# A message tile of 16 x 23 x 4 instead of 64 x 23 in a four-layer graph network

### What is the reference?

```python
def _L0(features, src, dst, w, W, b):            # layer one
    ...
    h = features * d_out                          # rsqrt of the out degree
    m = h[src] * w[:, None]
    agg = jax.ops.segment_sum(m, dst, num_segments=n)
    h = agg * d_in
    return h @ W.T + b
def _L1(x, edge_index, edge_attr, W, b, eps):     # layer two
    msg = jax.nn.relu(x[src] + edge_attr)
    agg = jax.ops.segment_sum(msg, dst, num_segments=x.shape[0])
    h = (1.0 + eps) * x + agg
    return jax.nn.relu(h @ W.T + b)
def _L2(...):                                     # layer three
    ...
        mask = (edge_type == r).astype(jnp.float32)
        msg = src_feats @ rw * mask[:, None]      # rw: one of 32 relations
        out = out.at[target_idx].add(msg)
    ...
    return out / in_degree[:, None] + x @ self_weight + bias
def _L3(h, weight, norm, src, dst, rel_type):     # layer four, 16 relations
    transformed = jnp.einsum('nd,rdo->nro', h, weight)
    msg = transformed[src, rel_type] * norm
    return jax.nn.relu(jax.ops.segment_sum(msg, dst, num_segments=n_nodes))
x = _layernorm(x + _L0(...))
x = _layernorm(x + _L1(...))
x = _layernorm(x + _L2(...))
x = _layernorm(x + _L3(...))
```

### What was edited?

The message tile `msgT` becomes 16 groups x 23 slots x 4 features: four neighbouring features lie together, and a slot's next group is 92 elements further. The three scans over 22, 22 and 20 features become four scans over 16 features each, which read and write every fourth element. The staging of the row numbers `idx` moves from VectorE to ScalarE. Layer two takes 7 instead of 6 slots of a chunk by one-hot matmul, so its gathers fall from 17 to 16 per chunk; the buffers and semaphore counts of `pick`, `select` and `place` follow it, and an odd last slot has a `place` of its own. The diff, cut to its core:

```diff
@@ -52,10 +52,10 @@
...
     BANK = 512
-    KF = BANK // C
-    PICKS = 6
-    ALL_PICKS = [PICKS, PICKS, 2, 3]
-    NPP = PICKS // 2
+    Q = 4
+    GF = D // Q
+    ALL_PICKS = [6, 7, 2, 3]
+    PLACES = [-(-k // 2) for k in ALL_PICKS[:2]]
     CENTER = NPAD // 2
...
@@ -125,7 +125,7 @@
...
         masked = attr_mem[:, 0:R2 * D].rearrange("p (r f) -> p r f", f=D)
-        msgT = [sb(f"msgT{b}", [P, D, C]) for b in range(2)]
+        msgT = [sb(f"msgT{b}", [P, GF, C, Q]) for b in range(2)]
         run = [sb(f"run{b}", [P, C * D]) for b in range(2)]
...
@@ -212,11 +212,11 @@
...
 
-        keep = psB[:, 0:KF * C].rearrange("p (f t) -> p f t", t=C)
+        keep = psB[:, 0:GF * C].rearrange("p (g t) -> p g t", t=C)
         weights = psA[:, 0:SLOTS]
...
 
-        node_rows = psB[:, BANK:BANK + PICKS * P // 2].bitcast(fp16).rearrange("p (s e) -> p s e", e=P)
+        node_rows = psB[:, BANK:BANK + 8 * P // 2].bitcast(fp16).rearrange("p (s e) -> p s e", e=P)
 
...
@@ -241,6 +241,15 @@
...
             return psB[:, (h % 2) * 2 * BANK:(h % 2 + 1) * 2 * BANK]
+
+        def by_slot(tile):
+            return tile.rearrange("p g t q -> p t g q")
+
+        def slots_of(tile):
+            return tile.rearrange("p (t g q) -> p t g q", g=GF, q=Q)
+
+        def over_slots(v):
+            return v.unsqueeze(2).unsqueeze(3).broadcast_to([P, C, GF, Q])
 
...
@@ -550,7 +571,11 @@
...
                                same[:, bass.ds(trip * (2 * C) + b * C + 1, C - 1)]
-                               .unsqueeze(1).broadcast_to([P, KF, C - 1])).then_inc(s_keep, 1)
+                               .unsqueeze(1).broadcast_to([P, GF, C - 1])).then_inc(s_keep, 1)
+
+            def stage_rows(layer, trip, b):
+                nc.scalar.copy(idx[b][:, :], LAYER_ROWS[layer][
+                    :, bass.ds(trip * (2 * C) + (2 + b) * C, C)]).then_inc(s_idx[b], 1)
 
...
@@ -596,8 +621,9 @@
...
                             act.wait_ge(s_used[b], n + 1)
-                            nc.scalar.activation(msgT[b][:, :, :], msgT[b][:, :, :], ACT.Relu)\
+                            nc.scalar.activation(msgT[b][:, :, :, :], msgT[b][:, :, :, :], ACT.Relu)\
                                 .then_inc(s_relu[b], 1)
+                            stage_rows(layer, trip, b)
                             if next_chunk:
...
@@ -605,17 +631,18 @@
...
                                 act.wait_ge(s_put, rel_slots(layer, trip, b) + ALL_PICKS[layer])
-                            nc.scalar.copy(msgT[b][:, :, :].rearrange("p f t -> p t f"),
-                                           got[b][:, :].rearrange("p (t f) -> p t f", f=D)).then_inc(s_used[b], 1)
+                            nc.scalar.copy(by_slot(msgT[b][:, :, :, :]), slots_of(got[b][:, :])).then_inc(s_used[b], 1)
+                            stage_rows(layer, trip, b)
                         else:
                             spread(layer, trip, b)
+                            act.wait_ge(s_used[b], n + 1)
+                            stage_rows(layer, trip, b)
                         if layer > 1 and following(trip, b):
...
                             act.wait_ge(s_wr[b], n * 16)
-                        nc.scalar.copy(run[b][:, :].rearrange("p (t f) -> p f t", f=D),
-                                       msgT[b][:, :, :]).then_inc(s_run[b], 1)
+                        nc.scalar.copy(slots_of(run[b][:, :]), by_slot(msgT[b][:, :, :, :])).then_inc(s_run[b], 1)
                         if layer == 1 and next_chunk:
...
@@ -1056,26 +1083,28 @@
...
             def place(layer, trip, b, j):
-                n = pick_number(layer, trip, b)
-                v.wait_ge(s_mul, PICKS * n + 2 * j + 2)
-                at = (C - PICKS + 2 * j) * D
-                nc.vector.tensor_reduce(got[b][:, at:at + 2 * D].rearrange("p (s f) -> p s f", f=D),
-                                        picked(pair_number(layer, b, j)).rearrange("p s k f -> p s f k"),
+                K = ALL_PICKS[layer]
+                n = min(2, K - 2 * j)
+                v.wait_ge(s_mul, picks_before(layer, trip, b) + 2 * j + n)
+                at = (C - K + 2 * j) * D
+                nc.vector.tensor_reduce(got[b][:, at:at + n * D].rearrange("p (s f) -> p s f", f=D),
+                                        picked(pair_bank(layer, b, j))[:, 0:n].rearrange("p s k f -> p s f k"),
                                         AX.X, ALU.add).then_inc(s_filled, 1)
 
-            def select(layer, trip, b, slots):
-                n = pick_number(layer, trip, b)
-                if slots[0] == 0:
-                    v.wait_ge(s_rep, n + 1)
-                for i in slots:
-                    j, s = i // 2, i % 2
-                    if i >= HOTS or not (isinstance(n, int) and n == 0):
-                        v.wait_ge(s_mul, PICKS * n + i - HOTS + 1)
+            def select(layer, trip, b, of):
+                slots = picks_before(layer, trip, b)
+                if of[0] == 0:
+                    v.wait_ge(s_rep, pick_number(layer, trip, b) + 1)
+                for i in of:
+                    if some(slots + last_user(layer, i) + 1):
+                        v.wait_ge(s_mul, slots + last_user(layer, i) + 1)
                     nc.vector.tensor_tensor(
...
                         .broadcast_to([P, COLS, P]), ramp_src, ALU.is_equal).then_inc(s_sel, 1)
-                    if s == 1 and j:
-                        place(layer, trip, b, j - 1)
+                    if i % 2 and i > 1:
+                        place(layer, trip, b, i // 2 - 1)
+                if of[-1] == ALL_PICKS[layer] - 1 and ALL_PICKS[layer] % 2:
+                    place(layer, trip, b, PLACES[layer] - 2)
 
...
@@ -1129,50 +1158,47 @@
...
                         if layer < 2 and nxt and whole(trip, b):
-                            select(layer, *nxt, range(PICKS))
+                            select(layer, *nxt, range(ALL_PICKS[layer]))
                         if layer > 1 and nxt and whole(trip, b):
...
                         if layer < 2 and not whole(trip, b):
-                            place(layer, trip, b, NPP - 1)
-                            v.wait_ge(s_filled, NPP * (pick_number(layer, trip, b) + 1))
+                            place(layer, trip, b, PLACES[layer] - 1)
+                            v.wait_ge(s_filled, places_before(layer, trip, b) + PLACES[layer])
                         v.wait_ge(s_got[b], rows_in(layer, trip, b))
...
                             v.wait_ge(s_run[b], n)
-                        rows = got[b][:, :].rearrange("p (t f) -> p t f", f=D)
-                        msg = msgT[b][:, :, :].rearrange("p f t -> p t f")
+                        rows = slots_of(got[b][:, :])
+                        msg = by_slot(msgT[b][:, :, :, :])
                         if layer in (0, 3):
-                            nc.vector.tensor_tensor(msg, rows, weights[:, at].unsqueeze(2).broadcast_to([P, C, D]),
+                            nc.vector.tensor_tensor(msg, rows, over_slots(weights[:, at]),
                                                     ALU.mult).then_inc(s_used[b], 1)
...
                             v.wait_ge(s_aps, 2 * trip + b + 1)
-                            nc.vector.tensor_tensor(msg, rows, attr_ps.rearrange("p (t f) -> p t f", f=D),
-                                                    ALU.add).then_inc(s_used[b], 1)
-
-                        nc.vector.tensor_copy(idx[b][:, :], LAYER_ROWS[layer][
-                            :, bass.ds(trip * (2 * C) + (2 + b) * C, C)]).then_inc(s_idx[b], 1)
+                            nc.vector.tensor_tensor(msg, rows, slots_of(attr_ps), ALU.add).then_inc(s_used[b], 1)
+
                         if layer > 1 and nxt and not whole(trip, b):
...
                         if layer < 2 and nxt and not whole(trip, b):
-                            select(layer, *nxt, range(1, PICKS))
+                            select(layer, *nxt, range(1, ALL_PICKS[layer]))
                         if layer == 1:
...
                         nc.vector.scalar_tensor_tensor(
-                            msgT[b][:, :, 0], msgT[1 - b][:, :, C - 1], same[:, bass.ds(trip * (2 * C) + b * C, 1)],
-                            msgT[b][:, :, 0], ALU.mult, ALU.add).then_inc(s_mixed, 1)
+                            msgT[b][:, :, 0, :], msgT[1 - b][:, :, C - 1, :],
+                            same[:, bass.ds(trip * (2 * C) + b * C, 1)],
+                            msgT[b][:, :, 0, :], ALU.mult, ALU.add).then_inc(s_mixed, 1)
                         v.wait_ge(s_mixed, 2 * n + b + 1)
                         v.wait_ge(s_keep, 2 * n + b + 1)
-                        for f in range(0, D, KF):
-                            block_of = msgT[b][:, f:min(f + KF, D), :].rearrange("p f t -> p (f t)")
+                        for q in range(Q):
+                            lane = msgT[b][:, :, :, q].rearrange("p g t -> p (g t)")
                             last = nc.vector.tensor_tensor_scan(
```

(72 more changed lines are left out.)

### What does the profiler show before the change?

How to read it: one execution, slowest core, us unless ns; L and a number is a source line. 1 busy time by engine, 2 the same in 40 slices (tenths; PEclk the granted TensorE clock), 3 DMA queues, 4 the chain that set the end, 5 groups by cost and what they waited for, 6 DMA issues and landing times. The chain is left out here.

```text
span 3708.8 us, 58302 instructions
## 1 busy us (share of the span) xinstructions
PE 2352.1 (63%) x22671; PEld 1990.6 (54%) x22783; DVE 2991.9 (81%) x2634; ACT 831.9 (22%) x678; POOL 2579.1 (70%) x2698
## 2 busy tenths in 40 slices
PE   8578888887477777777645455554554555666652
PEld 8577778776466667665333333333433444444442
DVE  6789999997699999994377777777755988988895
ACT  0011111111132232224422222232331111111111
POOL 2577777776677777773377777777736777777775
PEclk9989998997698988887777777777777888888886
DMA  2112222222233343344412222212232212212221
GB/s 49 33 51 67 59 58 59 66 59 56 61 102 98 91 104 95 91 107 150 185 51 59 51 59 51 59 52 58 59 134 69 59 51 59 59 51 59 59 59 43
DMA packets 134728, 263.11 MB, mean 71 GB/s; under 512 B 62981, under 2 KB 62981, under 8 KB 131381
## 3 DMA queue, kind: packets, MB, share of 16 engines
q1 hardware_dynamic: 46182, 173.10, 13.2%
q0 software_dynamic: 85344, 87.56, 12.4%
q10 hardware_dynamic: 3149, 1.71, 0.2%
HBM read 117.40 MB, written 144.26 MB: 71 GB/s over the span
## 5 line engine op out<-in xcount | busy, mean ns | idle before, releaser
L498 POOL DMA_INDIRECT got<-table,idx x2567 | 2441.4, 951 | 949.2 <-issue 773.9
L617 ACT COPY run<-msgT 128x1472 f32<-128x1472 f32 x136 | 377.4, 2775 | 973.1 <-DVE msgT L1173 973.0
L1074 DVE TENSOR_TENSOR ytiles<-psB,ytiles 128x3200 bf16<-128x3200 f16 x264 | 478.8, 1814 | 6.8 <-PE psB L730 1.7
L730 PE MATMUL psB<-hist_mem,ytiles 128*128 128x192 bf16 x3300 | 349.8, 272 | 208.9 <-DVE ytiles L1074 208.9
L835 PE MATMUL psA<-ytiles,hist_mem 128*128 128x128 bf16 x6600 | 456.3, 239 | 30.9 <-DVE ytiles L1090 30.9
L835 PEld LDWEIGHTS psA<-ytiles,hist_mem 128*128 128x128 bf16 x6600 | 445.7, 109 | 47.4 <-DVE ytiles L1090 31.4
L1173 DVE TENSOR_TENSOR_SCAN msgT<-psB,msgT 128x506 f32<-128x506 f32 (+1 forms) x408 | 451.3, 1161 | 4.8
L730 PEld LDWEIGHTS psB<-hist_mem,ytiles 128*128 128x128 bf16 x3300 | 313.6, 109 | 230.6 <-DVE ytiles L1074 200.4
L1122 DVE TENSOR_REDUCE got<-attr_mem 128x64 f32<-128x1024 f32 (+1 forms) x165 | 430.1, 2607 | 5.7
L807 PE MATMUL psB<-ident_h,src_c 128*128 128x128 f16 x165 | 30.8, 282 | 594.5 <-DVE ytiles L1090 396.6
L730 PE MATMUL psB<-parts,ytiles 128*128 128x192 bf16 x3300 | 349.5, 272 | 88.2 <-DVE ytiles L1074 88.2
(11 more groups left out here) (196 smaller groups left out, 3152.0 us busy)
## 6 DMA issues: line engine op xcount, KB each, us to landing
running_sums<-run SPq DMA_DIRECT2D x136, 736.0 KB
got<-table,idx POOLq DMA_INDIRECT x2567
table<-ytiles SPq DMA_DIRECT2D x25, 1024.0 KB, 3.9
attr_mem<-in_edge_attr_dram SPq DMA_DIRECT2D x68, 368.0 KB
table<-ytiles SPq DMA_DIRECT2D x25, 512.0 KB, 2.7
ends_sum<-running_sums,end_i POOLq DMA_INDIRECT x100, 2.5
table<-side SPq DMA_DIRECT2D x5, 160.0 KB, 2.2
table<-feats SPq DMA_DIRECT2D x5, 160.0 KB, 2.0
```

The source lines that it names most:

```text
L498: nc.gpsimd.indirect_dma_start(out=got[b][:, s * D:(s + 1) * D], out_offset=None, in_=tables[layer], in_offset=bass.IndirectOffsetOnAxis(a ...
L617: nc.scalar.copy(run[b][:, :].rearrange("p (t f) -> p f t", f=D), msgT[b][:, :, :]).then_inc(s_run[b], 1)
L730: last = nc.tensor.matmul(picked(pair_number(layer, b, j))[:, s, :, :].rearrange("p k f -> p (k f)"), hot_src[i % HOTS][:, c, :], table_pa ...
L1074: nc.vector.tensor_tensor(hot_src[i % HOTS], node_rows[:, i, :].unsqueeze(1) .broadcast_to([P, COLS, P]), ramp_src, ALU.is_equal).then_inc ...
```

### How long did it take before?

| | before |
|---|---|
| median of 3 runs | 3706.88 us (3705.62 to 3708.99) |
| span of the profiled execution | 3708.8 us |
| VectorE busy | 2991.9 us (81%), 2634 instructions |
| GpSimd busy | 2579.1 us (70%), 2698 instructions |
| TensorE busy | 2352.1 us (63%), 22671 instructions |
| ScalarE busy | 831.9 us (22%), 678 instructions |

### Faster or slower?

New time over old: 1.0196, so slower.

The changed kernel takes 3779.28 us (median of 4 runs, 3776.13 to 3785.19) against 3707.35 us (the kernel before, median of 4 runs): a ratio of 1.0196, 95% interval 1.0182 to 1.0210. It is slower by 72 us. The profiled execution took 3785.19 us, its span is 3783.2 us, 74.4 us above the span before.

A forecast was written before the change was run, and what follows sets the result against it. It took VectorE to bound layer one and GpSimd's gathers the other three. Gains of 36 us in layer one, 20 in layer two and 12 at layer ends sum to 68, giving 3639 us; predicted 3640, range 3614 to 3702.

The forecast's parts named there:

- it stays near 19.4 busy, about 20.6 with its waits for matmuls: Layer two, VectorE per chunk: an added 1.81 us select offsets 1.8 us saved in the multiply; layer gain 20 us.
- about 22.4 us per chunk falls to GpSimd's 21.2: Layer one: VectorE sets the pace until the cheaper multiply leaves it to GpSimd's gathers; 33 x 1.1 = 36 us gained.
- about 1.9 us when four neighbours are written together: Message step's multiply of 1472 elements: falls from 3.68 us to about 1.9, 1.8 us less per chunk.
- four strided ones to take the same: VectorE's scans: four strided scans take the 3.32 us in all of the earlier scans.
- the strongest way to the other side: Strided scans cost 1.9 us more per chunk; layer two loses 43 us, total about 3750 us; chance of slower overall 0.16.
- 4 x 3 = 12 us: Ends of the four layers: exposed last multiply saves 1.8 us and copy of the sums perhaps 1.3 each.

### Why was the prediction wrong?

I forecast 3640 us (3614 to 3702) and a gain of 68 us; the kernel became 72 us slower. The main cause is an instruction order that the seventh pick of layer two brings. For each picked slot VectorE builds a one-hot (a select), TensorE multiplies it with the table (a pick), and VectorE adds the result into the gathered rows, for two slots at a time (a `place`). VectorE issues the `place` of the fifth and sixth slot right behind its seventh select and ahead of carry and scan. TensorE, with `i == K - 2`, waits for that seventh select and replicates the next chunk's source numbers before it runs the sixth pick, which the `place` needs. VectorE therefore stands 3.3 us for TensorE in every chunk, some 69 us over the 21 chunks between 1100 and 1600 us. Together with a shorter wait for an earlier pick that is 82.8 us, 3.9 us per chunk, where the kernel before waited 0.8. Layer two takes 23.58 us per chunk instead of 21.23: 33 x 2.35 = 78 us. With that `place` moved behind the scan the kernel took 3696.88 us, with TensorE's replication moved behind the sixth pick 3696.37 us, with both 3674.07 us, and with six picks and all else as changed 3702.48 us. With the row numbers staged by VectorE again it stayed at 3778.26 us, so ScalarE's staging is not the cause.

Point by point:

- The second layer's time of VectorE per chunk, where "it stays near 19.4 busy, about 20.6 with its waits for matmuls", is the step that failed and turned the sign. Busy was right: 405.47 / 500 x 23.58 = 19.1 us. The waits for matmuls were not: I put them at 1.2 us, which no row I had named shows (the kernel before has 14.7 + 4.9 us over some 24 chunks, 0.8 us each), and they are 3.9 us. I priced the instruction that was added and did not follow, across the two queues, what the new `place` waits for: that is the term at fault, 1.2 us where 3.9 was measured. The sum was not out of reach: with the two moves the layer takes 20.39 us per chunk.
- The first layer, "about 22.4 us per chunk falls to GpSimd's 21.2", worth 36 us, failed too. The 22.0 and 23.2 us that I read were single distances in a timeline; over all 34 chunks the multiply starts give

```profile
L1147 DVE TENSOR_TENSOR msgT<-got,psA x34: 3677/3680/3684, 171.9 to 883.3; 128x1472 f32<-128x1472 f32 x34
```

  which is (883.3 - 171.9) / 33 = 21.56 us, and in the changed kernel

```profile
L1176 DVE TENSOR_TENSOR msgT<-got,psA x34: 1686/1687/1689, 173.3 to 888.7; 128x1472 f32<-128x1472 f32 x34
```

  21.68 us. The step that failed is the claim that VectorE sets this layer's pace. The gathers set it before as after: between 172 and 884 us of the kernel before, GpSimd waited for VectorE only 7.0 us beside the 0.30 us between two gathers. So 2 us less of VectorE's work became waiting for gathers, 92.1 us in 32 waits ahead of the multiplies where it was 16.3 us in 2. That fits the gain of only 0.2% from the layout and the staging without the seventh pick. The sum slips as well: 22.4 less 21.2 is 1.2 us, not 1.1, so 40 us by its own figures.
- The multiply, "about 1.9 us when four neighbours are written together", was right: 1.69 us for 3.68. The Trainium skill, Advanced Engine Details and Errata, section SBUF Cachelines, says that SBUF has lines of 16 bytes and that an access wants at least two hits on a line for full speed; the multiply agrees, with 2.50 ns per element at a stride of 92 bytes and 1.15 ns in runs of 16 bytes. The scans do not show it: the new ones step 16 bytes from one element to the next, so that neighbours in a scan never share such a line, and took 3.37 us where those over neighbouring elements took 3.32.
- The scans, "four strided ones to take the same", were right: 3.37 against 3.32 us. So the strongest way to the other side that I named, strided scans at 1.9 us more per chunk and 3750 us, is not what happened, though the end came out on its side.
- The layer ends, where the last multiply and the copy of the sums lie in the open, "4 x 3 = 12 us", were right. From the start of layer two's last message step to its first gather of the sums it took 15.8 us before (1681.5 to 1697.3) and 12.4 us after (1762.2 to 1774.6). In layers one, three and four it took 17.3, 14.2 and 14.1 us before and 15.2, 11.1 and 10.9 after, so the four ends gave 11.8 us. Little of it reached the total: layer one's chunks cost 4 us more, and outside layer two the kernel came out even (0.4 us longer).

### What carries over to other kernels?

When a change lengthens a chain of requests between two in-order engines, write out for the last link which instruction of either queue each wait stands behind: one more item of 1.8 us cost 2.35 us a chunk here because a consumer was queued ahead of independent work while its producer stood behind the item's own request. Take an engine's pace from the first and the last start over all repetitions (21.56 us here), not from two neighbours in a timeline (22.0 and 23.2 us). Work saved on an engine that keeps step with another's gathers was worth next to nothing here until the gathers got fewer: the new layout, with the row numbers staged by ScalarE, gave 0.2% with 17 gathers, and with 16 gathers and the waits moved the layout alone was worth 115 us (3674.07 against 3789.30 us).

### What did the runs show of the hardware?

- The scans did not pay for a stride of 16 bytes: 1472 elements in four scans that touch every fourth fp32 took 3.37 us, in three contiguous scans 3.32 us. A multiply of the same 1472 elements took 3.68 us with writes 92 bytes apart and 1.69 us with runs of 16 bytes.
- ScalarE's copies gain too: its copy into the message tile in layer three went from 3717 to 1418 ns (writes 92 bytes apart against runs of 16 bytes), and the copy of the sums from 2775 to 1421 ns (writes 256 bytes apart against contiguous writes that read runs of 16 bytes).
- A pick of 25 matmuls takes different times in one chunk of the changed kernel, here by windows of TensorE alone (length, busy, granted clock, DMA, GB/s):

```profile
1317.28:1321.10 3.82, 3.82 (x25) 0.52 0.56 117
1321.20:1327.40 6.20, 6.20 (x77) 1.00 0.17 26
```

  The pick that starts at 1317.28 runs at a granted 0.52, nearly all of it at the lower level (1.2 GHz), and takes 4.01 us; the three behind it run at 1.00 (2.4 GHz) and take 2.23 us for the first and 4.29 us for the next two together. Ahead of it TensorE had stood 3.90 us before one pick and 1.05 us before this one. That such waits bring the clock down was not tried: with the `place` moved behind the scan, TensorE stood 1.92 and 1.99 us ahead of two picks of one chunk (from 1321.86 us), and they took 2.24 us each.
